# Two adapter layers on eight cores: the main product as seven Strassen quarter products in place of eight

**Trace summary.** How to read it: one execution, slowest core, us unless ns; L and a number is a source line. 1 busy time by engine, 2 the same in 40 slices (tenths; PEclk the granted TensorE clock), 3 DMA queues, 4 the chain that set the end, 5 groups by cost and what they waited for, 6 DMA issues and landing times.

```text
span 221.3 us, 2146 instructions; the slowest of 8 cores (217.3 to 221.3 us)
## 1 busy us (share of the span) xinstructions
PE 206.5 (93%) x872; PEld 164.7 (74%) x872; DVE 81.7 (37%) x98; ACT 69.8 (32%) x93; POOL 25.4 (11%) x20
## 2 busy tenths in 40 slices
PE   6696969998999599999999999999999999999993
PEld 3484858976778378888888888888888888888882
DVE  1556652699999942222222222222222222000000
ACT  2547463554566443111311131113111311020101
POOL 2500205734444100000000000000000000000000
PEclk9999999999999969999999999999999999999999
DMA  5999997062123369522523243224422200020101
GB/s 75 260 241 323 238 301 250 0 190 68 45 82 95 95 186 306 175 95 95 190 95 98 95 175 110 95 98 137 147 94 93 98 3 0 0 95 0 50 0 47
DMA packets 9817, 26.76 MB, mean 121 GB/s; under 512 B 1264, under 2 KB 1520, under 8 KB 9680
## 3 DMA queue, kind: packets, MB, share of 16 engines
q1 hardware_dynamic: 9504, 25.18, 36.8%
q0 software_dynamic: 304, 1.45, 2.1%
HBM read 22.43 MB, written 4.19 MB: 120 GB/s over the span
## 4 chain that ended last, share of the span: by engine, by line
PE 69%; DVE 14%; DMA 11%; ACT 1%; SPq 1%; issue 1%; ACTq 0%
PE bank L586 21%; PE bank L587 21%; PE bank L588 21%; DMA x_raw<-x_t 11%; DVE x_lo L453 7%; DVE x_raw L448 4%; PE bank L592 2%; PE bank L599 1%; PE bank L598 1%; DVE up L442 1%; SPq L218 1%; PE bank L607 1%; SPq L214 1%; DVE x_lo L394 1%; PE bank L608 1%
## 5 line engine op out<-in xcount | busy, mean ns | idle before, releaser
L586 PE MATMUL bank<-x_hi,w_hi 128*128 128x512 f32 x254 | 101.6, 400 | 3.7 <-DVE x_lo L394 1.8
L587 PE MATMUL bank<-x_lo,w_hi 128*128 128x512 f32 x254 | 101.2, 398 | 0.0
L588 PE MATMUL bank<-x_hi,w_lo 128*128 128x512 f32 x254 | 100.7, 397 | 0.0
L586 PEld LDWEIGHTS bank<-x_hi,w_hi 128*128 128x128 f32 x254 | 48.2, 190 | 16.6 <-issue 2.6
L422 DVE TENSOR_TENSOR w_lo<-w_raw,w_hi 128x1024 fp32r<-128x1024 f32 x23 | 28.0, 1225 | 80.0 <-ACT w_hi L292 80.0
L588 PEld LDWEIGHTS bank<-x_hi,w_lo 128*128 128x128 f32 x254 | 48.4, 191 | 11.3
L587 PEld LDWEIGHTS bank<-x_lo,w_hi 128*128 128x128 f32 x254 | 48.5, 191 | 11.0
L292 ACT CAST w_hi<-w_raw 128x1024 fp32r<-128x1024 f32 x29 | 30.2, 1049 | 61.8 <-PE bank L588 58.7
L325 ACT ACTIVATE x_raw<-bank,bias_sb 128x512 f32<-128x512 f32 x16 | 10.3, 686 | 53.1 <-PE bank L592 53.1
L453 DVE TENSOR_TENSOR x_lo<-x_raw,x_hi 128x512 fp32r<-128x512 f32 x16 | 18.9, 1180 | 0.4 <-ACT x_hi L319 0.4
L573 POOL TENSOR_TENSOR w_lo<-w_raw,w_hi 128x1024 fp32r<-128x1024 f32 x6 | 16.2, 2694 | 20.1 <-ACT w_hi L292 20.0
(11 more groups left out here) (58 smaller groups left out, 65.3 us busy)
## 6 DMA issues: line engine op xcount, KB each, us to landing
w_raw<-w_t SPq DMA_DIRECT2D x29, 512.0 KB, 3.5
out_t<-x_raw SPq DMA_DIRECT2D x16, 256.0 KB, 2.2
x_raw<-x_t SPq DMA_DIRECT2D x10, 256.0 KB, 7.0
x_raw<-x_t SPq DMA_DIRECT2D x3, 512.0 KB, 8.4
w_raw<-w_t SPq DMA_DIRECT2D x5, 256.0 KB, 7.8
w_raw<-w_t SPq DMA_DIRECT2D x2, 128.0 KB, 5.6
ids<-ids_in POOLq DMA_DIRECT2D x1, 4.5 KB, 5.8
ba_raw<-ba_in,rows POOLq DMA_INDIRECT x1, 6.9
```

Of the source, the lines that this page charges most:

```text
L586: nc.tensor.matmul(bank, w_hi[:, slot, at], x_hi[:, k], start=start, stop=False)
L587: nc.tensor.matmul(bank, w_hi[:, slot, at], x_lo[:, k], start=False, stop=False)
L588: return nc.tensor.matmul(bank, w_lo[:, slot, at], x_hi[:, k], start=False, stop=False)
```

**Starting point.**

| what | before |
|---|---|
| time, median of 3 | 223.41 us |
| profiled execution, slowest core: span | 221.3 us |
| TensorE matmul busy | 206.5 us (93%), 872 matmuls |
| VectorE busy | 81.7 us (37%) |
| ScalarE busy | 69.8 us (32%) |
| GpSimd busy | 25.4 us |
| read, written | 22.43 MB, 4.19 MB |
| first adapter gather: issue starts, us from issue to landing | 8.37 us into the span, 6.9 us |
| second adapter gather: issue starts | 9.69 us into the span |
| store of one output tile, us to landing | 2.2 us |

**Reference program.**

```python
x = x + (x @ B0[id0].T) @ A0[id0].T                          # rank 16, id0 per batch entry
x = x + (x @ W.T + bias) + s[id1] * (x @ a1[id1].T) @ b1[id1].T   # W is 2048 x 2048, rank 16
```

**Modification.** W is cut into 2x2 quarters (halves of the depth, even and odd feature tiles) and the tokens into 2x2 quarters (halves of the depth, halves of the tokens). The output is then built of seven quarter products in place of eight. A strip is a pair of feature tiles, and there are eight strips. A product is eight depth steps of three matmuls with 256 columns. P1 and P2 of all strips come first (sixteen early products, in which the first quarter of the output is finished), then five late products a strip. VectorE makes the four token combinations once (S sums and their rests, 128x2048 each) and for every strip four combinations of W (T sums) and five rests, 128x1024 each, and it adds the products up with the bias. z and the layer 0 correction are done for each half of the tokens before any product, z as plain fp32 matmuls on x_raw with 256 columns; gc is gone. The initial gathers hold three copies of the adapter rows, and the pieces of W are 128x1024 as before, of one tile's width.

```diff
-
-PAIR = 2
+PAIR = 1
 PAIRS = KC // PAIR
 WIDTH = PAIR * P
-KQ = 4
+KQ = 8
 QUARTERS = KC // KQ
...
+            return n + 1 if n < BATCHES else n + 1 - BATCHES // 2
+
+
+        LATE = 5
+        T2, T3, T1, T4, B22 = range(LATE)
+        slots = [ops_x[:, 0], ops_x[:, 1], w_ops[:, 1], w_ops[:, 2], w_ops[:, 0],
+                 ops_a12[:, 0], ops_a12[:, 1]]
+        quads = [quads0, quads1]
+
+        def quad_chunk(s, i):
+
+            tile, half = ((0, 0), (1, 0), (1, 1), (0, 1))[i]
+            return (2 * s + tile) * QUARTERS + half
+
+        def late_raw(s, i):
+            q = quads[s % 2]
+            return (w_raw[:, s % 2], q[:, 1], q[:, 0], q[:, 3], q[:, 2])[i]
+
+        def late_slot(s, i):
+            return slots[(LATE * s + i) % len(slots)]
+
+        def late_banks(s):
+            return banks[4 * (s % 2):4 * (s % 2) + 4]
...
+            def load_quads(s):
+                if s == 0:
+                    sp.wait_ge(product_done, 3 * FIRST)
+                elif s == 1:
+                    sp.wait_ge(s_ready, 4)
+                else:
+                    sp.wait_ge(t_ready, LATE * (s - 1))
+                for i in range(4):
+                    sp.dma_start(quads[s % 2][:, i], w_t[quad_chunk(s, i)]
+                                 ).then_inc(quad_landed[s % 2][i], 16)
+
...
+            def round_w(j):
+                act.wait_ge(raw_landed[j % RAW], 16 * (j // RAW + 1))
+                if early_diagonal(j):
+                    act.wait_ge(diagonal_added, early_diagonals(j))
+                if j >= OPS:
+                    act.wait_ge(product_done, j - OPS + 1)
+                nc.scalar.copy(w_ops[:, j % OPS, 0], w_raw[:, j % RAW]).then_inc(w_rounded, 1)
+
...
+            def round_x1(n):
+                to, half = ((xa11, 0), (xa12, 0), (None, 1), (xa22, 1))[n // (BATCHES // 2)]
+                k, kk = 2 * (n % BATCHES), 2 * (n % (BATCHES // 2))
+                act.wait_ge(x1_added, n + 1)
+                nc.scalar.copy(to[:, kk:kk + 2, 0:H], x_raw[:, k:k + 2, half * H:(half + 1) * H]
+                               ).then_inc(x1_rounded, 1)
+
+            def save_p1(j):
+                s = EARLY[j][1]
+                act.wait_ge(product_done, j + 1)
+                nc.scalar.copy(u2[:, s], banks[4 + s % 4][:, 0:H]).then_inc(p1_saved, 1)
+
...
+            def round_s(i):
+                to, raw = ((xs1, a22), (xs3, a21), (xs2, a11), (xs4, a12))[i]
+                act.wait_ge(s_summed, i + 1)
+                nc.scalar.copy(to[:, :, 0:H], raw).then_inc(s_rounded, 1)
+
+            def round_t(s, i):
+                n = LATE * s + i
+                if i == B22:
+                    act.wait_ge(quad_landed[s % 2][2], 16 * (s // 2 + 1))
+                    act.wait_ge(quad_diagonal_added, 2 * (s + 1))
+                else:
+                    act.wait_ge(t_summed, 4 * s + (2, 3, 1, 4)[i])
+                if n < 2:
+                    act.wait_ge(s_ready, 4)
+                elif n < len(slots):
+                    act.wait_ge(product_done, (0, 0, 14, 15, 16, 16, 16)[n])
+                else:
+                    act.wait_ge(late_done, n - len(slots) + 1)
+                nc.scalar.copy(late_slot(s, i)[:, 0], late_raw(s, i)).then_inc(t_rounded, 1)
 
...
+            def add_x1(n):
+                k, half = 2 * (n % BATCHES), n // BATCHES
+                to = x_raw[:, k:k + 2, half * H:(half + 1) * H]
+                dve.wait_ge(corrected, n + 1)
+                nc.vector.tensor_tensor(to, corr_banks[n % 3][:].rearrange("p (k t) -> p k t", k=2), to, ALU.add
                                         ).then_inc(x1_added, 1)
 
-            def rest_x1(k):
-                dve.wait_ge(x1_rounded, k + 1)
-                nc.vector.tensor_tensor(x_lo[:, k], x_raw[:, k], x_hi[:, k].bitcast(F32), ALU.subtract
-                                        ).then_inc(x1_ready, 1)
-
-
+            def rest_x1(n):
+                of, half = ((xa11, 0), (xa12, 0), (None, 1), (xa22, 1))[n // (BATCHES // 2)]
+                k, kk = 2 * (n % BATCHES), 2 * (n % (BATCHES // 2))
+                dve.wait_ge(x1_rounded, x1_operands(n))
+                nc.vector.tensor_tensor(of[:, kk:kk + 2, H:TOK], x_raw[:, k:k + 2, half * H:(half + 1) * H],
+                                        of[:, kk:kk + 2, 0:H].bitcast(F32), ALU.subtract).then_inc(x1_ready, 1)
+
+            def sum_s(i):
+
+                if i == 0:
+                    dve.wait_ge(x1_ready, x1_operands(2 * BATCHES - 1))
+                elif i >= 2:
+                    dve.wait_ge(s_summed, i)
+                to, p, q, op = ((a22, a21, a22, ALU.add), (a21, a11, a21, ALU.subtract),
+                                (a11, a22, a11, ALU.subtract), (a12, a12, a11, ALU.subtract))[i]
+                nc.vector.tensor_tensor(to, p, q, op).then_inc(s_summed, 1)
+
+            def rest_s(i):
+                of, raw = ((xs1, a22), (xs3, a21), (xs2, a11), (xs4, a12))[i]
+                dve.wait_ge(s_rounded, i + 1)
+                nc.vector.tensor_tensor(of[:, :, H:TOK], raw, of[:, :, 0:H].bitcast(F32), ALU.subtract
+                                        ).then_inc(s_ready, 1)
+
+            def sum_t(s, i):
+
+                q = quads[s % 2]
+                b11, b12, b22, b21 = q[:, 0], q[:, 1], q[:, 2], q[:, 3]
+                t2 = w_raw[:, s % 2]
+                for n in ((0, 1), (2,), (), (3,))[i]:
+                    dve.wait_ge(quad_landed[s % 2][n], 16 * (s // 2 + 1))
+                if i == 0:
+                    dve.wait_ge(quad_diagonal_added, 2 * s + 2)
+                if i == 1:
+                    dve.wait_ge(t_summed, 4 * s + 1)
+                    if s < 2:
+                        dve.wait_ge(w_ready, len(EARLY))
+                if i == 3:
+                    dve.wait_ge(t_summed, 4 * s + 3)
+                to, p, r = ((b11, b12, b11), (t2, b22, b11), (b12, b22, b12), (b21, b21, t2))[i]
+                nc.vector.tensor_tensor(to, p, r, ALU.subtract).then_inc(t_summed, 1)
+
+            def rest_t(s, i):
+                to = late_slot(s, i)
+                dve.wait_ge(t_rounded, LATE * s + i + 1)
+                nc.vector.tensor_tensor(to[:, 1], late_raw(s, i), to[:, 0].bitcast(F32), ALU.subtract
+                                        ).then_inc(t_ready, 1)
+
+            def post(s, i):
+
+                p6, p7, p5, p4 = late_banks(s)
+                dve.wait_ge(late_done, LATE * s + i + 1)
+                if i == 0:
+                    dve.wait_ge(p1_saved, STRIPS)
+                    nc.vector.tensor_tensor(u2[:, s], p6[:, 0:H], u2[:, s], ALU.add).then_inc(posted, 1)
+                elif i == 1:
+                    dve.wait_ge(posted, LATE * s + 1)
+                    nc.vector.tensor_tensor(u3[:, s % 2], p7[:, 0:H], u2[:, s], ALU.add).then_inc(posted, 1)
+                else:
+                    m = STRIPS + 3 * s + i - 2
+                    t = 2 * s + (1, 0, 1)[i - 2]
+                    bank_ = (p5, p4, p5)[i - 2]
+                    plus = (u3[:, s % 2], u3[:, s % 2], u2[:, s])[i - 2]
+                    dve.wait_ge(stored[m % STAGE], 16 * (m // STAGE))
+                    if i == 2:
+                        dve.wait_ge(posted, LATE * s + 2)
+                    nc.vector.scalar_tensor_tensor(
+                        out=stage_of(m), in0=bank_[:, 0:H], scalar=bias_sb[:, t:t + 1], in1=plus,
+                        op0=ALU.add, op1=ALU.add).then_inc(posted, 1)
+
+            nc.vector.memset(zc[:].bitcast(F32), 0.0).then_inc(cleared, 1)
+            nc.vector.memset(warm[:], 0.0).then_inc(warm_set, 1)
...
+            rest_x1(12)
+            add_x1(13)
+            rest_w(11)
+            rest_x1(13)
+            add_x1(14)
+            rest_w(12)
+            rest_x1(14)
+            add_x1(15)
+            rest_w(13)
+            rest_x1(15)
+            sum_s(0)
+            rest_w(14)
+            sum_s(1)
+            rest_w(15)
+            sum_s(2)
+            rest_s(0)
+            sum_s(3)
+            rest_s(1)
+            rest_s(2)
+            rest_s(3)
+
+            sum_t(0, 0)
+            sum_t(0, 1)
+            sum_t(0, 2)
+            rest_t(0, T2)
+            sum_t(0, 3)
+            rest_t(0, T3)
+            rest_t(0, T1)
+            rest_t(0, T4)
+            rest_t(0, B22)
+            for s in range(STRIPS):
+                more = s + 1 < STRIPS
+                if more:
+                    sum_t(s + 1, 0)
+                    sum_t(s + 1, 1)
+                if s:
+                    post(s - 1, 4)
+                post(s, 0)
+                if more:
+                    sum_t(s + 1, 2)
+                    rest_t(s + 1, T2)
+                post(s, 1)
+                if more:
+                    sum_t(s + 1, 3)
+                    rest_t(s + 1, T3)
+                post(s, 2)
+                if more:
+                    rest_t(s + 1, T1)
+                    rest_t(s + 1, T4)
+                post(s, 3)
+                if more:
```

(305 more changed lines are left out.)

649 lines of the change are left out of this document (239 added, 410 removed).

**Outcome.** Slower: a run takes 6.9% more time than it did.

The changed kernel takes 239.05 us (median of 4, 238.11 to 239.76) beside 223.24 us for the kernel before in the same rounds: ratio 1.069, 95% interval 1.066 to 1.073. The prediction was 225 us with a range from 214 to 234 us, so it missed on the slow side. The slowest core's span went from 221.3 to 236.8 us.

A forecast was written before the change was run, and what follows sets the result against it. TensorE was taken to bound the late part, after a start held back by gathers, z and VectorE's token sums. Late start 103 + late part 117 + last addition and store 3 + span-to-time 2 = 225 us, range 214 to 234 us.

The forecast's parts named there:

- the narrow matmul: TensorE's 256-column matmuls: about 0.119 us each, slightly over half a wide one; 1344 take 160 us against 177 us, saving 17 us.
- the passes behind the last early piece of W: VectorE after the last early rest of W: six token-sum passes, three T sums and one rest, 14.7 + 4.9 = 19.6 us.
- TensorE's idle stretch there: Between early and late products: three buffered products cover 8.6 us of VectorE's 19.6 us, so TensorE idles about 11 to 15 us.
- when that stretch begins: End of the early products, with second half of z, corrections and wait for x1: near 89 us.
- the late part: Late products of the eight strips: start near 103 us, TensorE-bound at 14.6 us a strip against VectorE's 13, 117 us in all.
- z as the term that holds back the start: Before the first product: z of the first token half, four fp32 passes, 7.6 us after gathers of about 17 us.
- the clock: Behind TensorE's idle stretch between early and late products: the halved clock follows and costs about 2 us.
- The stronger rival before the runs: Set against the token-sum theory: late first product, fp32 z and narrow matmuls are the main cause; without sums, above 229 us; no chance given.

**Why the prediction was wrong.**

**The main cause: a serial stretch on VectorE.** Between the early products (P1 and P2 of all strips) and the late ones, VectorE makes the four token combinations and their rests and then the first W combinations. TensorE gets 5.9 us of work in 27 us there (86.0 to 113.0 us), so 21 us are lost, more than the 16 us that seven products instead of eight save. With the token sums alone left out the kernel took 221.24 us against 224.76 us of the kernel before in the same rounds and 239.05 us of the changed one. The measured time is 14 us above the forecast of 225 us: 10 us of it lie in a late part that starts later and 4 us in its length. That the kernel would be slower had been forecast by 2 us, with a chance of 0.53; it was slower by 16 us.

**Right: the narrow matmul.** It was priced at 0.119 us from a pair of 288 and 256 columns and measured 0.12 us. The Trainium skill (TensorE: Matmul & The Clock Gate, "Wait — 56ns, not 53.3ns?") puts a small fixed cost on top of the columns of every matmul; the trace agrees in kind, as halving 512 columns brought 0.231 us to 0.12 us and not to 0.1155 us, though both are longer than by its figure.

**Right in kind: the passes behind the last early piece of W.** Forecast 19.6 us, measured 18.1 us; a pass over 128x2048 took 2.28 us and not 2.45 us.

**Right by luck: TensorE's idle stretch there.** Forecast 11 to 15 us, measured 13.35 us, but by another sum. The forecast let three buffered products (8.6 us) run over VectorE's passes. Only one was left, as TensorE had caught up and itself waited for that last rest; it ran from 94.95 to 99.7 us, 4.7 us, most of it at the halved clock.

**Wrong: when that stretch begins.** The forecast let the early products end near 89 us, TensorE idle 11 to 15 us, and the late part start near 103 us. They ended at 99.7 us and it started at 113.0 us; these 10 us are the largest error. The last rest of W, from which the 19.6 us were counted, ended at 94.9 us and not at 83.4 us. I had counted VectorE's passes but put its waits at nothing. Of the eight token passes the prediction counted the six behind the last rest of W; the other two lie between the last rests of W, and each time ScalarE's list put the rounding of a token sum ahead of the piece of W that VectorE wanted next. That cost VectorE two waits of 2.9 us, besides one of 1.6 us before them. With only ScalarE's order turned round the kernel took 233.73 us, 5.3 us less. Seen from TensorE, the 10.7 us by which the early products end too late are 4.2 us of waits for the last two rests of W (2.3 and 1.9 us), 3.2 us because these two products ran mostly at the halved clock, to which TensorE fell with those waits, 2.7 us because the first product started at 31.65 us instead of 29 us, and 0.6 us that are left over.

**Wrong: z as the term that holds back the start.** I had put z at 7.6 us on the path. It took 10.1 us, since TensorE, idle for 9.6 us shortly before, ran its first 6 us at half pace: a recorded matmul every 0.43 us, then one every 0.216 us. At the latter pace its 32 records would need 6.9 us, so the four passes allowed for an fp32 matmul were a little too many. Yet with twelve of sixteen steps removed from both halves the first product came only 1.4 us earlier in the mean over the cores (2.2 us, counted from the gathered adapters) and the kernel took 235.79 us. The chain of the gathers, the first piece of W, GpSimd's identity and the rounding holds the start almost as long. That run had the halved clock at its first products as a side effect, so what z costs at the start stays open within a few us.

**Wrong: the clock.** About 2 us were charged for the halved clock behind the gap. The granted clock did fall to 0.50, from about 102 to 116 us. The Trainium skill (TensorE: Matmul & The Clock Gate, "What's actually happening") says that the throttled state is the default and activity releases it; this case agrees, as with 54 filler matmuls in the gap the first late product ran at the full clock on seven of the eight cores. But the kernel then took 240.00 us, no less. TensorE instead waited 2.5 us for VectorE's additions ahead of the fifth late product (1.1 us without the fillers), and on six cores the clock fell again behind that wait. On the core where it did not, the late part took 121.1 us, as long as without the fillers.

**Too small: the late part.** Forecast 117 us, measured 121.0 us (113.0 to 234.0 us). Eight strips of 123 matmuls at 0.12 us are 118.1 us; of the rest 1.4 us are the first late product at half pace and 1.1 us the wait for VectorE ahead of the last product of the first strip. VectorE's additions took 0.42 to 0.48 us each. From 142 us on TensorE is full, as forecast.

The stronger rival before the runs, that a late first product and costlier matmuls alone eat the gain, falls as the main cause: both are still present in the kernel without token sums, which is 1.7% faster than the kernel before (interval 1.1 to 2.2%). They do cost something: that kernel gains 3.5 us of the 16 us that seven products save. How the other 12 us or so divide between the start, z and the rest was not measured, and how much of the sums a better order could hide was not tried.

**What to carry to other kernels.**

A scheme that trades matmuls for additions moves work to VectorE, and what counts is not its share of the whole but the place where all of it must be done before TensorE can go on: add up the passes between the last operand of one phase and the first of the next, and compare that with the matmuls still buffered. Then walk through the lists of the two engines that prepare operands in turns, since one item in another order on each side becomes a wait on every handoff. A cost that TensorE pays while VectorE is behind, such as the halved clock behind the seam here, is no cost of the kernel, and its removal moves the wait to the next meeting point.

**What the runs showed of the hardware.**

On the slowest core of the changed kernel TensorE's matmul pace was half for about 6 us at the start (18 to 24 us), while the granted clock was shown as 1.00 in every 2 us stretch. Other cores show that this was the clock all the same: core 7 had the same half pace with a granted clock of 0.50 until about 22 us, as had cores 3, 5 and 6. So where row and pace disagree early in a kernel, go by the pace. The first two lines are the slowest core's, the next two core 7's:

```profile
22.00:24.00 2.00, 2.00 (x7) 1.00 1.06 305
24.00:26.00 2.00, 2.00 (x11) 1.00 0.67 154
```

```profile
20.00:22.00 2.00, 2.00 (x7) 0.50 1.05 376
24.00:26.00 2.00, 2.00 (x11) 1.00 0.85 182
```

In the seam of the slowest core row and pace agree, with 11 or 12 matmuls in 2 us at the halved clock and 19 at 1.00. The clock also fell in the last two early products, each behind a wait of about 2 us (2.3 and 1.9 us):

```profile
90.00:92.00 2.00, 2.00 (x11) 0.50 0.06 25
...
96.00:98.00 2.00, 2.00 (x11) 0.50 0.00 0
...
114.00:116.00 2.00, 2.00 (x12) 0.51 0.91 201
116.00:118.00 2.00, 2.00 (x19) 1.00 1.00 386
```

These are stretches of the kernel after, with TensorE's busy time and count, the granted clock, the DMA share and GB/s. An fp32 matmul with 256 columns is recorded as two matmuls. Among the early products eight records span 1.89 us from 53.87 us on, the last of them 0.38 us long, so their starts lie (1.89 - 0.38) / 7 = 0.216 us apart, 0.43 us for each fp32 matmul and 3.6 times an fp32r one. In the first half of z twelve records from 18.50 us on start 0.43 us apart, and from 23.94 us on they start 0.216 us apart; over all 32 records that is 0.31 us.
